# Order of the DMA queue's issues and place of one ScalarE copy in a three-layer interaction kernel

## The edit

SP's issues for a tile are put in a new order: first the five broadcast pieces of the next tile, each behind the product that frees it, and then the pair and stack copies. In the third tile the stores of the next block are issued behind the second broadcast piece, without the wait for the pairs' products, and the wait for the stores stands behind the broadcasts and the context copy, ahead of the pairs. ScalarE copies the stack to PSUM right ahead of its work for layer 0; before, it did so behind the fourth group of layer 1. `STORED_AFTER` is 1.

```diff
@@ -342,19 +343,16 @@
             sp.dma_start(ident[:], t["ident"]).then_inc(ident_loaded, 16)
             sp.dma_start(twice[:], t["twice"]).then_inc(twice_loaded, 16)
 
-            def store_x0t(i, pairs_used=None):
+            def store_x0t(i):
 
                 rows = x0t_dram[i, :, :, :].rearrange("q f (d b) -> (f d) q b", b=P)
                 again = (WRAPPED - FIELDS) * D_TILE
                 whole = TURNED_FIRST * D_TILE
                 sp.wait_ge(turn_evac, TURNS * i + 1)
                 sp.dma_start(rows[0:whole, :, :], x0t[:, :, :]).then_inc(x0t_stored, 16)
-                if pairs_used is not None:
-                    sp.wait_ge(product_ready, pairs_used)
                 sp.dma_start(rows[whole + TURN_LAST:, :, :], x0t[0:again, :, :]).then_inc(x0t_stored, 16)
                 sp.wait_ge(turn_evac, TURNS * (i + 1))
                 sp.dma_start(rows[whole:whole + TURN_LAST, :, :], x0t_last).then_inc(x0t_stored, 16)
-                sp.wait_ge(x0t_stored, STORES * (i + 1))
 
             def source(i, row, q, dims):
                 at = x0t_dram[i, q, row, :]
@@ -381,6 +379,7 @@
                         .then_inc(bcast_loaded[k], 16)
 
             store_x0t(0)
+            sp.wait_ge(x0t_stored, STORES)
             load_pair(0, 0)
             sp.wait_ge(w_made, 1)
             sp.wait_ge(w_twin_loaded, 16 * 2)
@@ -392,24 +391,23 @@
             def loads(i, last=False):
                 for q in range(TILES):
                     _, _, second = layers(i, q, last)
-                    if q == 2 and not last:
-                        store_x0t(i + 1, number(i, second[0]))
-                    elif not (last and q >= 2):
-                        sp.wait_ge(product_ready, number(i, second[0]))
-                    if not (last and q >= 2):
-                        load_pair(*((i, q + 2) if q < 2 else (i + 1, q - 2)))
+                    if not (last and q == TILES - 1):
+                        for k in range(PIECES):
+
+                            sp.wait_ge(product_ready, number(i, second[(k + 1) * PIECE // GROUP - 1]) + 1)
+                            load_bcast(*((i, q + 1) if q < TILES - 1 else (i + 1, 0)), k)
+                            if q == 2 and k == STORED_AFTER and not last:
+                                store_x0t(i + 1)
                     if q == 2:
                         if not is_first(i):
                             sp.wait_ge(h1_ready, i)
                         else:
                             sp.wait_ge(zeroed, 1)
                         sp.dma_start(context_now[0:CONTEXT, :], t["context_t"][i, :, :]).then_inc(context_loaded, 16)
-                    if last and q == TILES - 1:
-                        break
-                    for k in range(PIECES):
-
-                        sp.wait_ge(product_ready, number(i, second[(k + 1) * PIECE // GROUP - 1]) + 1)
-                        load_bcast(*((i, q + 1) if q < TILES - 1 else (i + 1, 0)), k)
+                    if q == 2 and not last:
+                        sp.wait_ge(x0t_stored, STORES * (i + 2))
+                    if not (last and q >= 2):
+                        load_pair(*((i, q + 2) if q < 2 else (i + 1, q - 2)))
 
             loads(0)
             with sp.Fori(1, BLOCKS - 1) as i:
@@ -642,8 +640,6 @@
                     tile = TILES * i + q
 
                     def before_first():
-                        if next_zeroth:
-                            stack(tile + 1)
                         if not (first and q == 0):
                             direct_all(tile - 1, q - 1, number(i, first_layer[0]))
                         if q == 1 and not first:
@@ -670,6 +666,8 @@
                                         (second_layer, before_second)):
                         if not layer:
                             then()
+                        elif layer is next_zeroth:
+                            stack(tile + 1)
                         for group in layer:
                             if group.kind != WHOLE:
                                 high_part(i, group)
```

More of the change, by code:

```diff
@@ L60 @@
 EVAC_AFTER = 3
+STORED_AFTER = 1
 CONTEXT = 16
```

## The program it belongs to

```python
e = jnp.stack([tbl_0[ids[:, 0]], ..., tbl_38[ids[:, 38]]], axis=1)   # 2048 x 39 x 16
x0 = xk = e
for idx, (W, b) in enumerate(params):                                # three layers, 128 outputs each
    z = jnp.einsum('bhd,bkd,hks->bsd', x0, xk, W) + b[None, :, None]
    z = jax.nn.relu(z)
    if idx != n_layers - 1:
        xk = z[:, :64, :]
        direct.append(z[:, 64:, :])
    else:
        direct.append(z)
logit = jnp.sum(jnp.concatenate(direct, axis=1), axis=-1)
h = jnp.concatenate([logit, dense_ctx], axis=1)
h = jnp.maximum(h @ W_top1 + b_top1, 0.0)
h = jnp.maximum(h @ W_top2 + b_top2, 0.0)
y = h @ W_top3
```

## Baseline

| what | before |
|---|---|
| time, median of 3 runs (range) | 2585.44 us (2584.73 to 2587.29) |
| profiled execution: its own time / span | 2588.73 us / 2586.9 us |
| mean granted TensorE clock | 0.997 |
| TensorE busy | 2476.9 us (96%) |
| VectorE busy | 2244.9 us (87%) |
| GpSimd busy | 2130.7 us (82%) |
| ScalarE busy | 1293.9 us (50%) |
| SP's DMA queue | 461.35 MB, 58.6% of 16 engines' span |

### Profiler output for the unedited kernel

One profiled execution on the slowest core, in us unless ns is written; L12 is line 12 of the kernel. 1 busy time (PEld: TensorE's weight loads), 2 busy tenths in 40 slices (PEclk: granted clock), 3 DMA queues, 4 the chain that ended last, 5 costly groups with the idle time before them and its releaser, 6 DMA issues.

```text
span 2586.9 us, 32534 instructions
## 1 busy us (share of the span) xinstructions
PE 2476.9 (96%) x8896; PEld 1597.8 (62%) x8896; DVE 2244.9 (87%) x2042; ACT 1293.9 (50%) x1504; POOL 2130.7 (82%) x1303
## 2 busy tenths in 40 slices
PE   0599999999999999999999999999999999999998
PEld 0366666666666666666666666666666666666665
DVE  1599989899888989989899888989989899888986
ACT  1255545445455555545545455545545545455543
POOL 6698888888887888889888888988889888886654
PEclk9999999999999999999999999999999999999999
DMA  4757657566666647657566666647656666666631
GB/s 90 174 197 223 185 161 218 150 203 212 160 194 206 187 157 221 191 156 214 153 205 207 171 188 205 197 144 220 202 150 209 164 201 200 186 179 199 213 126 72
DMA packets 122575, 471.44 MB, mean 182 GB/s; under 512 B 26091, under 2 KB 58030, under 8 KB 82291
## 3 DMA queue, kind: packets, MB, share of 16 engines
q1 hardware_dynamic: 93520, 461.35, 58.6%
q0 software_dynamic: 19968, 5.15, 2.3%
q10 hardware_dynamic: 9059, 4.60, 0.7%
HBM read 463.34 MB, written 7.61 MB: 182 GB/s over the span
## 4 chain that ended last, share of the span: by engine, by line
PE 81%; DMA 10%; DVE 2%; POOL 2%; issue 2%; SPq 2%; ACT 1%; DVEq 0%; POOLq 0%; ACTq 0%
PE z_bank L864 31%; PE z_bank L840 15%; PE z_bank L877 15%; PE z_bank L879 14%; DMA x_bcast<-x0t_scratch 8%; PE xk L832 3%; PE side L896 2%; POOL gathered_x L434 2%; DMA x_stack<-x0t_scratch 1%; PE side L904 1%; DVE split_products L728 1%; DVE products L728 1%; ACT product_hi L574 1%; DMA x0t_scratch<-hid 0%; ACT direct L593 0%
## 5 line engine op out<-in xcount | busy, mean ns | idle before, releaser
L442 POOL TENSOR_TENSOR product_lo<-products,product_hi 128x1024 fp32r<-128x1024 f32 (+1 forms) x640 | 1522.6, 2397 | 288.0 <-ACT product_hi L574 276.4
L728 DVE TENSOR_TENSOR products<-xk,x_bcast 128x1024 f32<-128x1024 f32 x1024 | 1210.8, 1211 | 97.2 <-DMA x_bcast<-x0t_scratch 54.1
L574 ACT CAST product_hi<-products 128x1024 fp32r<-128x1024 f32 (+1 forms) x640 | 672.0, 1050 | 868.9 <-DVE products L728 839.5
L864 PE MATMUL z_bank<-products,w_whole 128*128 128x512 f32 (+2 forms) x2176 | 1026.0, 594 | 3.9 <-DVE products L728 3.7
L877 PE MATMUL z_bank<-product_hi,w_hi 128*128 128x512 f32 (+1 forms) x1920 | 853.9, 454 | 31.4 <-ACT product_hi L574 31.1
L840 PE MATMUL z_bank<-product_lo,w_hi 128*128 128x512 f32 (+1 forms) x1920 | 727.8, 460 | 2.2 <-POOL product_lo L442 2.2
L434 POOL DMA_INDIRECT gathered_x<-in_tbl,ids_now x624 | 601.9, 965 | 143.6 <-issue 129.3
L879 PE MATMUL z_bank<-product_hi,w_lo 128*128 128x512 f32 (+1 forms) x1792 | 704.7, 393 | 0.0
L864 PEld LDWEIGHTS z_bank<-products,w_whole 128*128 128x128 f32 (+2 forms) x2176 | 405.8, 189 | 313.8 <-issue 265.6
L840 PEld LDWEIGHTS z_bank<-product_lo,w_hi 128*128 128x128 f32 (+1 forms) x1920 | 355.6, 189 | 227.7 <-issue 129.5
L877 PEld LDWEIGHTS z_bank<-product_hi,w_hi 128*128 128x128 f32 (+1 forms) x1920 | 361.9, 189 | 189.3 <-issue 79.9
(11 more groups left out here) (34 smaller groups left out, 536.8 us busy)
## 6 DMA issues: line engine op xcount, KB each, us to landing
x_bcast<-x0t_scratch SPq DMA_DIRECT2D x256, 1024.0 KB, 9.6
x_pair<-x0t_scratch SPq DMA_DIRECT2D x128, 546.0 KB
x_bcast<-x0t_scratch SPq DMA_DIRECT2D x64, 768.0 KB
x_pair<-x0t_scratch SPq DMA_DIRECT2D x64, 468.0 KB
x_bcast<-x0t_scratch SPq DMA_DIRECT2D x64, 256.0 KB
x_stack<-x0t_scratch SPq DMA_DIRECT2D x192, 78.0 KB
gathered_x<-in_tbl,ids_now POOLq DMA_INDIRECT x624, 7.9
x0t_scratch<-x0t SPq DMA_DIRECT2D x16, 256.0 KB
```

What stands on the lines that cost most here:

```text
L442: nc.gpsimd.tensor_tensor(product_lo[0:r, at, 0:group.n, :], product_of(i, group, group.c, group.n), product_hi[0:r, at, 0:group.n, :].bit ...
L574: nc.scalar.copy(product_hi[0:r, at, 0:group.n, :], product_of(i, group, group.c, group.n))\
L728: last = nc.vector.tensor_tensor(product_of(i, group, c, n), a.unsqueeze(1).broadcast_to([r, n, COLS]), b, ALU.mult)
L864: last = nc.tensor.matmul(z_now, w_whole[0:r, place[which, c], :], product_of(i, group, c, 1)[:, 0, :], start=(c == 0), stop=(ends and lat ...
```

## Measured

Slower: a run takes 2.3% more time than it did.

| what | before | after |
|---|---|---|
| time, median of 4 runs (range) | 2586.25 us (2584.73 to 2587.29) | 2645.28 us (2640.75 to 2649.85) |
| ratio to before (95% interval) | 1 | 1.0229 (1.021 to 1.0247) |
| profiled execution: its own time / span | 2588.73 / 2586.9 us | 2649.85 / 2648.0 us |
| mean granted TensorE clock | 0.997 | 0.988 |
| VectorE busy | 2244.9 us | 2237.1 us |

A forecast was written before the change was run, and what follows sets the result against it. TensorE was taken as the bound, busy 96% of the span, with VectorE a few microseconds ahead. Fifteen block changes at 1.28 to 1.7 us give 19 to 25 us, taken as 22 us: 2563 us, range 2550 to 2582.

The forecast's parts named there:

- the bound is TensorE, fed by VectorE with a few microseconds of lead: Whole kernel: TensorE busy 96% of the span at full clock; VectorE, at 87%, runs a few microseconds ahead.
- the wait for broadcasts costs 1.28 to 1.7 us in each block: Third tile of each block but the last: VectorE's broadcast wait costs 1.28 to 1.7 us; fifteen give 19 to 25 us.
- The lower bound: Third tile: layer-2 feed spacing of 38.60 us against 37.32 us, so the disturbed tile costs 1.28 us more.
- moving the stack copy on ScalarE is free: ScalarE, each tile: the stack copy moves to where ScalarE is otherwise idle, with the work unchanged.
- the pairs are needed only by layer 0 of the next tile: Pair copies behind the broadcasts: only the next tile's layer 0 needs them, so landing later should cost nothing.
- The strongest way to the other side: Later pairs or stack copy hold VectorE, 0.3 us of TensorE time in each of 63 tiles, about 2604 us; slower 0.06.

## Review

### Why the prediction was wrong

The forecast was 2563 us; the change gave 2645.28 us, 59.0 us over the kernel before.

**Main cause.** SP now issues each tile's pair and stack copies behind the five broadcasts, and they land after VectorE wants them for layer 0. ScalarE's wait for them rose from 23.7 to 413.3 us. With the third tile's pair copies alone cut to one chunk of six or seven, and all else as changed, the kernel took 2571.1 us, 74 us less. In that kernel layer 0 of the next block's first tile multiplied old data; the full copies had landed 10 us before SP's next copy went out (1183.57 and 1193.74 in the changed kernel), so their bytes held up no other copy of SP. The third tile's new order alone cost 25.0 us and that of the other three tiles alone 27.9 us, so neither is the whole of the loss.

**That the bound is TensorE, fed by VectorE with a few microseconds of lead: right.** After the change, with pairs that SP issued in a fourth tile, VectorE stood 4.26 us ahead of layer 0 and TensorE only 0.62 us:

```profile
1047.26 0.32 SPq L367 DMA_DIRECT2D x_stack<-x0t_scratch  x1
...
1060.90 0.59 ACT L564 COPY x_stack_now<-x_stack 117x512 f32<-117x512 f32 x1 [5.71 <-DMA x_stack<-x0t_scratch]
...
1061.68 1.23 DVE L726 TENSOR_TENSOR products<-x_stack_now,x_pair 117x1024 f32<-117x1024 f32 x1 [4.26 <-ACT x_stack_now L564]
...
1065.86 1.12 PE L830 MATMUL xk<-xk_once,twice 128*128 128x512 f32 x2 [0.62 <-ACT xk_once L579]
```

With the pairs of the third tile that followed, VectorE stood 8.78 us and TensorE 5.00 us. What goes beyond the lead is paid.

**That the wait for broadcasts costs 1.28 to 1.7 us in each block, and that the new order removes it: right, but sized too small.** The lower bound subtracts starts of two views: in the timeline of the kernel before alone, the two spacings of layer-2 feeds that it compares are 37.48 and 38.45 us, a difference of 0.97 and not 1.28 us. VectorE's wait for broadcasts fell from 54.1 to 4.3 us. With the third tile's pairs cut short, the mean spacing of TensorE's layer-1 feeds around it fell from 38.70 to 36.78 us, by 1.92 us. The gain is there, but in the changed kernel it is hidden under the loss.

**That moving the stack copy on ScalarE is free: right.** Moved alone, with SP's order as before, it gave 2584.8 us, a ratio of 0.9993 (0.9983 to 1.0003).

**That the pairs are needed only by layer 0 of the next tile, "so landing later should cost nothing": this step failed.** The prediction never priced the pair copies' landing. In the third tile the change put them 12.7 us behind the first broadcast, where they had stood 3.4 us ahead of it, and the prediction did not ask how long they take. Two stretches of the changed kernel show it, the first with broadcasts in flight, the second with pairs and stacks (columns: window, length, busy us and instructions of five engines, granted clock, DMA share, GB/s):

```profile
1034.80:1044.00 9.20, 9.20 (x34) 6.21 (x33) 9.20 (x10) 5.63 (x7) 9.04 (x5) 1.00 1.01 385
1048.00:1058.00 10.00, 10.00 (x38) 6.88 (x37) 9.43 (x9) 5.14 (x6) 9.57 (x6) 1.00 0.85 192
```

The pairs keep the DMA engines nearly as busy at half the rate. Their 1.8 MB (two bands of 546 KB, one of 468 KB, three stacks of 78 KB) take about 9.6 us at that rate, an estimate, and ScalarE had them 13.6 us behind the last issue (1047.26 to 1060.90). In the third tile the next block's stores stand among the broadcasts, and it was 17.6 us (1165.98 to 1183.57). VectorE was through with layer 1, and so ready for layer 0, some 10 us behind the last issue in both (at 1057.43 and 1175.57), so both were late. The page DMA: Bandwidth & Descriptors of the Trainium skill, section Rules for kernel authors, advises 128 partitions and at least 1 MiB for each DMA for full bandwidth. The trace agrees in the rates: the broadcasts write 128 partitions, a pair copy 39; no run here separates the partitions from the other differences of the two copies.

**The strongest way to the other side** named the right mechanism, later pairs holding VectorE, at 0.3 us of TensorE time for each tile and about 2604 us. Measured over the middle blocks it is 4.2 us for a block, about 1 us for each tile, net of the gain; so the rival had this term too small by a factor of three.

**What the forecast did not have at all** is the clock. TensorE stood 1.47 to 5.00 us behind the third tile of each of fifteen blocks, and twelve of these stalls were followed by some 3 to 7 us at a granted clock of 0.50, 1.2 GHz. The mean clock fell from 0.997 to 0.988, which is worth about 24 of the 59.0 us, an estimate. With the stores put ahead of the broadcasts the stall was shorter, the mean clock was 0.997 again, and the kernel took 2615.4 us. The page TensorE: Matmul & The Clock Gate of the Trainium skill, section HAM oscillation — how this bites in real kernels, describes the same pattern, a wait for a DMA after which the matmuls run at half clock; the trace agrees, with 0.50 behind twelve of the fifteen stalls.

How far the rest divides between the stall itself and the thinner lead with which VectorE enters the next tile was not tried apart.

### What to carry to other kernels

Before a copy is moved back in a queue, find its landing time in the trace and its consumer's start, and subtract; "needed only later" is no number. A slow copy belongs where the DMA engines are idle: put ahead of the broadcasts here it filled such a gap (before the change, DMA share 0.15 from 1030 to 1041, ahead of the first pair copy at 1041.17), behind them it was late, and among them it made the broadcasts late (2790.1 us). A stall of the bounding engine that is a few microseconds longer can cost twice, once as the stall and again as a lower clock behind it.

### What the runs showed of the hardware that was not expected

Copies that keep the DMA engines busy for 0.85 of the time moved 192 GB/s, where others at 1.01 moved 385 GB/s: the DMA share says that the engines are taken, not that they move much. And in a TensorE stall of 5.00 us that ended at 1186.71 the granted clock was still 1.00 from 1184 to 1186; the fall to 0.50 came at the stall's end, and the clock stayed there beyond 1192 with TensorE fully busy. With the third tile alone in the new order a stall of 2.05 us, which ended at 383.86, was also followed by a fall: the clock was 1.00 until 384.5 and 0.50 from 385 to 391, while TensorE was at work again.
